# Weighting gathered table rows on ScalarE and adding them on TensorE in a language-model tower

## The chip, the core and the metric

The kernel runs on one core of one Trainium2 chip. The metric is the device time of one execution in microseconds (us), as the median over runs of the same kernel on the same chip. One more execution was taken with the hardware profiler on, and all rows of the trace below come from it. The engines are named as in the trace: PE (TensorE, matmul), PEld (its weight load), DVE (VectorE), ACT (ScalarE), POOL (GpSimd), SP (the queue that issues plain DMAs).

## The reference

The reference is a small language model tower over 8 sequences of 512 tokens with width 64: a byte encoder, a windowed attention, a mixture of experts, a second attention, and a last layer that reads a large table by product keys. The change touches the last two, cut here to what matters. All shapes are float32; in the run they are 8 sequences of 512 tokens.

```python
def _L1_attn_ref(x, Wqkv, bqkv, W0, b0):          # 8 heads of 64
    qkv = x @ Wqkv + bqkv
    q, k, v = jnp.reshape(qkv, (3, b, n, d, h))
    score = jnp.einsum('bnqh,btqh->bnth', q, k) * d ** (-0.5)
    attn = jax.nn.softmax(score, axis=1)
    av = jnp.einsum('bnnh,bnqh->bnqh', attn, v)    # only the diagonal of attn is used
    return av.reshape(b, n, d * h) @ W0 + b0

def _L1_ffn_ref(x, Wq_pk, pk_keys, Wq, keys_table, values_table, Wo):
    q = (x @ Wq).reshape(b, n, HEADS, DIM) * DIM ** (-0.5)
    # product keys: the best 16 of 64 scores twice, the best 16 of the 16*16 sums,
    # their softmax as weights, their places as rows of a table of 8*4096 rows
    kv_scores, indices = _pk(x, Wq_pk, pk_keys)
    ind = indices + offsets[None, None, :, None]
    k = jnp.einsum('bnhk,bnhkd->bnhd', kv_scores, keys_table[ind])    # 16 rows per token and head
    v = jnp.einsum('bnhk,bnhkd->bnhd', kv_scores, values_table[ind])
    sim = jnp.einsum('bihd,bjhd->bhij', q, k)      # causal attention over the sequence
    attn = jax.nn.softmax(jnp.where(causal, sim, neg), axis=-1)
    out = jnp.einsum('bhij,bjhd->bhid', attn, v)
    return out.transpose(0, 2, 1, 3).reshape(b, n, HEADS * DIM) @ Wo
```

For each of 4096 tokens and 8 heads, 16 rows of 128 numbers (64 of a key, 64 of a value) are fetched from the table, each is multiplied by its weight, and the 16 are added. That weighted sum is what the change moves to other engines.

## The kernel before, in words

The program is a chain of four stages, `tower_tok`, `shifted_attention`, `experts_and_projection` and `sequence_pipeline`. Only the last one changes. It holds both layers above and runs them as a pipeline over the sequences. A **round** `c` (from -1 to 8) does three things side by side for three different sequences: the diagonal attention of sequence c+1 (`r.dia`), the table lookup of sequence c (`r.mix`), and the causal attention of sequence c-1 (`r.cau`). A round has 32 **units** `j`. A unit is one head of one **tile** of 128 tokens, so a tile is 8 units and a round is 4 tiles. `rounds` (L1496) writes rounds -1 and 0 out, puts rounds 1 to 6 into a hardware loop of three passes with two rounds each, and writes rounds 7 and 8 out.

Each engine has its own list of instructions, written by hand in the order of the loop over `j`; an engine starts an instruction only after all before it in its list, and engines wait for one another by semaphores (`wait_ge` on the waiting side, `then_inc` on the other).

What each engine does in a unit `j` of a full round, in its order:

- **POOL** (L1714 to L1729) fetches the rows of unit `j`: it waits that the row numbers of the tile are there (`row_ready`) and that the slot is free (`rows_used`), and then issues 16 indirect DMAs, one for each of the 16 rows of every token, of 128 rows of 512 bytes. There are 4 slots (`GSLOTS`), each of 128 x 2048 numbers, so POOL can be 4 units ahead of whoever empties the slots.
- **DVE** (L2089) does, in order: `diagonal_unit(j)`, which finds maximum and diagonal of the scores of the diagonal attention; one of seven pieces of `choose` (L2019), which finds the row numbers and weights of the tile after the current one; `causal_max(j)`; `causal_normalise(j-2)`; and `mix(j)` (L2052). Piece 0 of `choose` (unit 0 of a tile) is a `best8` over 16 groups: 16 MAX8 and 16 pairs of MATCH_REPLACE8 and FIND_INDEX8. Pieces 5 and 6 turn the chosen places into row numbers (`table_rows`), and piece 6 ends with `row_ready` for the next tile. In unit 7 of a tile `diagonal_tile` (L1937) follows, which reads the bank `ps_v` with the values of the diagonal attention.
- **DVE's `mix(j)`** waits for the gathered slot, multiplies it by the weights (L2057, 128 x 2048), reduces it over the 16 rows into `kv` (L2059), and frees the slot (`rows_used`).
- **ACT** (L1849): exponentials of the diagonal scores and of the causal scores (L1869), copy of the transposed probabilities out of `ps_t` (L1878), in units 2 to 5 some copies for the tile chosen next, and in unit 7 a square root with its table load.
- **PE** (L1742): `diagonal_scores(j+1)`, `causal_scores(j+1)`, `causal_transposes(j-1)`, `causal_values(j-2)`, in units 2 to 4 the products for the next choice, in unit 7 four matmuls into `ps_v`, and in unit 1 the output projection of the tile before. At the start of a round with `r.cau` it transposes the keys of the sequence (L1806).
- **SP** loads queries, keys and values of the next sequence (L1693), after it has stored the output of the last one (L1707).

## Time and profile before

| | us |
|---|---|
| median of 3 runs | 8313.63 |
| lowest and highest run | 8234.55, 8321.24 |
| the profiled execution, its own time | 8366.26 |
| its span, first to last instruction | 8364.3 |
| last stage, first gather to last gather | 1649 to 8176 |

| engine | busy us | share of the span |
|---|---|---|
| PE | 2933.1 | 35% |
| DVE | 4634.8 | 55% |
| ACT | 1276.1 | 15% |
| POOL | 4732.9 | 57% |

The shares are averages over four stages with different limits. The last stage takes four fifths of the span, and there the granted TensorE clock is 0.50 of full speed, that is, the level of 1.2 GHz. An idle time in a row is put down to what released the engine: another engine's instruction, a DMA, "issue" where the profile shows nothing it waited for, or "remote" where it found no releaser. A group "A<-B" in a row is output<-input by the names of the program.

### The profile page before, as it was taken

To read this page: it belongs to the slowest core of one execution; us is meant where nothing else is said; L and a number is where in the kernel's file an instruction comes from. 1 tells how busy PE (TensorE), PEld (TensorE's weight loads), DVE (VectorE), ACT (ScalarE), POOL (GpSimd) and SP (SyncE) were. 2 spreads that over 40 slices of the span, in tenths; PEclk is the share of its full clock that TensorE was granted. 3 is DMA by queue.
4 is the path that set the end of the run, shared out by engine and by line. 5 is a ranking of instruction groups with operands and counts; after the bars stand their busy time and mean duration, and the time that the engine had idled before them with its cause. 6 is when DMAs were issued, how large, how long until landed. Compare 5 with 4: busy or idle time off the path is not lost.

```text
span 8364.3 us, 48114 instructions
## 1 busy us (share of the span) xinstructions
PE 2933.1 (35%) x9994; PEld 1849.5 (22%) x9994; DVE 4634.8 (55%) x12390; ACT 1276.1 (15%) x2443; POOL 4732.9 (57%) x4418
## 2 busy tenths in 40 slices
PE   3569989511112222222322332323222322221127
PEld 1247654200001112111211221212111211111126
DVE  4667754555556555555565546655655565555442
ACT  1246743200000001000100010101000100000002
POOL 4135520077776665676665666766756676657670
PEclk7578876555555555555555555555555555555555
DMA  1000012121121111111211121112111211111110
GB/s 23 9 5 5 4 32 79 52 60 44 44 60 41 41 41 46 48 45 41 58 42 40 41 58 41 45 40 58 45 37 40 58 45 40 41 36 46 41 45 8
DMA packets 202975, 339.37 MB, mean 41 GB/s; under 512 B 117359, under 2 KB 117940, under 8 KB 202688
## 3 DMA queue, kind: packets, MB, share of 16 engines
q0 software_dynamic: 135168, 272.90, 13.1%
q1 hardware_dynamic: 67520, 63.39, 2.4%
q8 instruction: 88, 1.44, 0.1%
q14 instruction: 199, 1.63, 0.1%
HBM read 305.60 MB, written 30.43 MB: 40 GB/s over the span
## 4 chain that ended last, share of the span: by engine, by line
DVE 31%; issue 26%; another core or an unknown queue 11%; POOL 9%; PE 3%; ACT 1%; DMA 0%; DVEq 0%; ACTq 0%; POOLq 0%; SPq 0%
POOL sq_rows L1726 9%; DVE sq_kv L2059 8%; DVE sq_rows L2057 5%; DVE sq_is_cand L2014 2%; DVE sq_row_f L2016 2%; DVE sq_is_cand L2012 2%; DVE sq_top_at L1980 2%; DVE sq_sim_rest L1979 2%; DVE sq_d_negmax L1927 1%; DVE sq_top L1976 1%; PE sq_ps_d L1754 1%; DVE sq_top_at L1988 1%; DVE sq_diag_out L1926 1%; DVE sq_best_at L1988 1%
## 5 line engine op out<-in xcount | busy, mean ns | idle before, releaser
L1726 POOL DMA_INDIRECT sq_rows<-in_L_ffn_table,sq_row x4096 | 4256.6, 1039 | 2398.5 <-issue 1251.8
L1765 PE MATMUL sq_ps_c<-sq_kT,sq_qT 64*128 64x128 f32 (+2 forms) x384 | 225.2, 688 | 2332.6 <-ACT sq_prob L1869 1828.1
L2059 DVE TENSOR_REDUCE sq_kv<-sq_rows 128x128 f32<-128x2048 f32 x256 | 921.7, 3601 | 17.8 <-DVE sq_rows L2057 6.5
L1754 PE MATMUL sq_ps_d<-sq_d_q,sq_d_k 64*128 64x512 f32 x512 | 504.2, 1128 | 978.0 <-ACT sq_exp_out L1863 672.6
L1765 PEld LDWEIGHTS sq_ps_c<-sq_kT,sq_qT 64*128 64x128 f32 x384 | 104.8, 315 | 2540.2 <-ACT sq_prob L1869 1919.9
L1869 ACT ACTIVATE sq_prob<-sq_ps_c,sq_c_negmax 128x128 f32<-128x128 f32 (+3 forms) x256 | 134.8, 527 | 3348.0 <-DVE sq_c_negmax L2068 2784.4
L2057 DVE TENSOR_TENSOR sq_rows<-sq_rows,sq_weight 128x2048 f32<-128x2048 f32 x256 | 585.4, 2287 | 95.3 <-DMA sq_rows<-in_L_ffn_table,sq_row 76.6
L952 POOL TENSOR_TENSOR at_psum_p<-at_prob 128x1024 f32<-128x1024 f32 x128 | 301.8, 2358 | 316.8 <-ACT at_prob L903 313.4
L1863 ACT ACTIVATE sq_exp_out<-sq_ps_d,sq_d_bias 128x512 f32<-128x512 f32 x256 | 175.9, 687 | 1909.9 <-DVE sq_d_bias L1930 1352.6
L1754 PEld LDWEIGHTS sq_ps_d<-sq_d_q,sq_d_k 64*128 64x128 f32 x512 | 126.3, 309 | 1144.3 <-ACT sq_exp_out L1863 753.8
L1783 PE MATMUL sq_ps_o<-sq_kv,sq_probT 128*128 128x64 f32 x1280 | 304.7, 404 | 117.9 <-issue 87.7
L816 DVE CUSTOM_DVE_ANT_1 at_att<-at_ps_att,at_bias 128x1024 f32<-128x1024 f32 x256 | 303.2, 1222 | 72.4 <-PE at_ps_att L995 43.5
L1783 PEld LDWEIGHTS sq_ps_o<-sq_kv,sq_probT 128*128 128x128 f32 x1280 | 302.7, 332 | 129.8 <-issue 97.4
L1980 DVE FIND_INDEX8 sq_top_at<-sq_top,sq_sim 128x8 uint32<-128x64 f32 x512 | 115.3, 225 | 361.1 <-issue 361.0
L1979 DVE MATCH_REPLACE8 sq_sim_rest<-sq_top,sq_sim 128x64 f32<-128x64 f32 x512 | 110.0, 215 | 339.7 <-issue 339.7
L2014 DVE TENSOR_TENSOR sq_is_cand<-sq_is_cand,sq_cand_row 128x800 f32<-128x800 f32 x256 | 254.4, 994 | 26.7 <-DVE sq_is_cand L2012 8.8
L903 ACT ACTIVATE at_prob<-at_att,at_negmax 128x2048 f32<-128x2048 f32 x128 | 255.5, 1996 | 72.2 <-DVE at_negmax L819 72.2
L1007 PEld LDWEIGHTS at_ps_pT<-at_ident,at_psum_p 128*128 128x128 f32 x2048 | 257.0, 199 | 40.1 <-issue 34.5
L1766 PE MATMUL sq_ps_c<-sq_kT,sq_qT 64*128 64x128 f32 x512 | 170.8, 435 | 271.1 <-ACT sq_prob L1869 200.1
L1007 PE MATMUL at_ps_pT<-at_ident,at_psum_p 128*128 128x128 f32 x2048 | 264.2, 284 | 0.0
L2016 DVE TENSOR_REDUCE sq_row_f<-sq_is_cand 128x16 f32<-128x800 f32 x256 | 252.4, 986 | 17.3 <-DVE sq_is_cand L2014 6.8
L1926 DVE TENSOR_TENSOR sq_diag_out<-sq_ps_d,sq_ident 128x128 f32<-128x128 f32 x256 | 74.5, 291 | 322.0 <-PE sq_ps_d L1754 236.4
(345 smaller groups left out, 6258.8 us busy)
## 6 DMA issues: line engine op xcount, KB each, us to landing
sq_rows<-in_L_ffn_table,sq_row POOLq DMA_INDIRECT x4096
qkvT<-exp_rows SPq DMA_DIRECT2D x32, 768.0 KB, 3.3
sq_d_q<-qkvT SPq DMA_DIRECT2D x8, 1024.0 KB
sq_d_k<-qkvT SPq DMA_DIRECT2D x8, 1024.0 KB
sq_d_v<-qkvT SPq DMA_DIRECT2D x8, 1024.0 KB
tok_rows<-in_L_tok_hash_rows,tok_idx_now POOLq DMA_INDIRECT x128
tok_chars<-in_x SPq DMA_DIRECT2D x8, 128.0 KB
h<-tok_h_tok SPq DMA_DIRECT2D x8, 128.0 KB, 2.0
```

Of the source, the lines that this page charges most:

```text
L816: dve.tensor_tensor_reduce(att[k][:, 2 * g:2 * g + 2, :], ps_att[g][:, :, :], bias[:, h, 2 * g:2 * g + 2, off:off + T], 1.0, -3.0e38, ALU. ...
L952: pool.tensor_tensor(psum_p[u % 3][:, :, :], prob[u % 2][:, 0:2, :], prob[u % 2][:, 2:4, :], ALU.add).then_inc(S["summed"], 1)
L1007: mm = pe.matmul(ps_pT[:, t * P:(t + 1) * P], psum_p[u % 3][:, j, t * P:(t + 1) * P], ident[:, :], start=(j == 0), stop=(j == NSH // 2 - 1))
L1726: pool.indirect_dma_start(rows[j % GSLOTS][:, k, :], None, w2["table"], bass.IndirectOffsetOnAxis(row[t % 2][:, h, k:k + 1], 0)).then_inc( ...
L1754: pe.matmul(ps_d[u % 2][:, :], d_k[f, h // 2, t * P:(t + 1) * P], d_q[f, h // 2, :], start=True, stop=True).then_inc(S["d_scores"], 1)
L1765: pe.matmul(ps_c[u % 2][:, 0:t * P], q, kT[f, h // 2, 0:t * P], start=True, stop=True)
L1783: mm = pe.matmul(ps_o[:, 0:D], probT[u % 2][:, k * P:(k + 1) * P], kv[1 - r.par][:, k, 1, h, :], start=(k == 0), stop=(k == t))
L1980: s.did(dve.max_index(at[:, g, 0:8], values[:, g, 0:8], source[:, g, :]))
L2014: s.did(dve.tensor_tensor(eq, eq, bc(cand_row[:, h, :], 1, TOPK), ALU.mult))
L2016: s.did(dve.tensor_reduce(row_f[:, h, :], eq, AX.X, ALU.add))
L2057: s.did(dve.tensor_tensor(slot[:, :, :], slot[:, :, :], bc(weight[t % 2][:, h, :], 2, KV), ALU.mult))
L2059: s.did(dve.tensor_reduce(kv[r.par][:, t, :, h, :], slot[:, :, :].rearrange("p j (m c) -> p m c j", m=2), AX.X, ALU.add))
```

## The change

POOL's list keeps its gathers. DVE no longer touches the gathered rows. ACT now takes each slot when it is there and multiplies its 16 rows by their weights in 16 instructions of 128 x 128, in place, with the weight as the `scale` of a copy. PE then adds them: four matmuls with the identity as one operand and 512 columns (4 rows of 128) of the slot as the other, accumulated in the bank `ps_v`. That leaves 4 partial sums of 128 numbers, which DVE reduces from the bank into `kv`. The bank `ps_v` is the one that holds the values of the diagonal attention in unit 7 of a tile, so two more waits order the two uses of it on PE. A slot becomes free for POOL with the last of the four matmuls (`mix_ps`), no longer with DVE's reduce. DVE does the reduce of unit `j-1` at the top of unit `j`, ahead of `diagonal_unit(j)`. The hardware loop over rounds 1 to 6 is gone: all ten rounds are written out, and the registers that held the pass number go with it.

```diff
 def rounds(eng, body):
-    body(Round(None, -1))
-    body(Round(None, 0))
-    with eng.Fori(0, B // 2 - 1) as q:
-        body(Round(q, 1))
-        body(Round(q, 2))
-    body(Round(None, B - 1))
-    body(Round(None, B))
+    for c in range(-1, B + 1):
+        body(Round(c))
...
@@ POOL
-                        held(pool, S["rows_used"], r.at(UN, j + 1), pool_passed)
+                        held(pool, S["mix_ps"], r.at(UN, j + 1), pool_passed)
...
@@ PE
+                    def mix(u):
+
+                        held(pe, S["mix_used"], r.at(UN, u + 1), pe_passed)
+                        if r.dia and u % HEADS2 == HEADS2 - 1:
+                            pe.wait_ge(S["d_vals_used"], r.at(TT, TT + u // HEADS2 + 2))
+                        held(pe, S["rows_weighted"], r.at(UN, u + 1), pe_passed)
+                        slot = rows[u % GSLOTS]
+                        for g in range(TOPK // 4):
+                            mm = pe.matmul(ps_v[:, :], ident[:, :], slot[:, 4 * g:4 * g + 4, :].rearrange("p k c -> p (k c)"), start=(g == 0), stop=(g == TOPK // 4 - 1))
+                        mm.then_inc(S["mix_ps"], 1)
...
                         if j < UN and h == 7 and r.dia:
                             pe.wait_ge(S["d_vals_used"], r.at(TT, TT + t + 1))
+                            if r.mix:
+                                pe.wait_ge(S["mix_used"], r.at(UN, j + 1))
...
+                        if r.mix and j < UN:
+                            mix(j)
...
@@ ACT, at the end of a unit
+                        if r.mix and j < UN:
+                            if h == 0:
+                                held(act, S["weight_ready"], r.at(TT, t + 1), act_passed)
+                            act.wait_ge(gathered[j % GSLOTS], r.at(16 * TOPK * UN // GSLOTS, 16 * TOPK * (j // GSLOTS + 1)))
+                            slot = rows[j % GSLOTS]
+                            for k in range(TOPK):
+                                ins = act.activation(slot[:, k, :], slot[:, k, :], ACT.Copy, scale=weight[t % 2][:, h, k:k + 1])
+                            ins.then_inc(S["rows_weighted"], 1)
...
@@ DVE
                 def mix(r, u):
 
                     t, h = divmod(u, HEADS2)
-                    slot = rows[u % GSLOTS]
-                    dve.wait_ge(gathered[u % GSLOTS], r.at(16 * TOPK * UN // GSLOTS, 16 * TOPK * (u // GSLOTS + 1)))
-                    s.did(dve.tensor_tensor(slot[:, :, :], slot[:, :, :], bc(weight[t % 2][:, h, :], 2, KV), ALU.mult))
-                    s.wait()
-                    s.did(dve.tensor_reduce(kv[r.par][:, t, :, h, :], slot[:, :, :].rearrange("p j (m c) -> p m c j", m=2), AX.X, ALU.add))
-                    s.wait()
-                    dve.sem_inc(S["rows_used"], 1)
+                    dve.wait_ge(S["mix_ps"], r.at(UN, u + 1 + GSLOTS))
+                    dve.tensor_reduce(kv[r.par][:, t, :, h, :], ps_v[:, :].rearrange("p (k m c) -> p m c k", k=4, m=2), AX.X, ALU.add).then_inc(S["mix_used"], 1)
...
                     for j in range(UN + 2):
                         t, h = divmod(j, 8)
+                        if r.mix and 1 <= j <= UN:
+                            mix(r, j - 1)
                         if r.dia and j < UN:
                             diagonal_unit(r, j)
...
-                        if r.mix and j < UN:
-                            mix(r, j)
```

How the order moves is seen on DVE and ACT in two neighbouring units of a full round. On DVE (diagonal maximum, `is` and `best` names are pieces of `choose`), before, from the end of one unit to the start of the next:

```order
3098 L2073 RECIPROCAL sq_c_inv<-sq_c_sums 128x1
3099 L2075 TENSOR_SCALAR sq_out<-sq_ps_o,sq_c_inv 128x64
3100 L2057 TENSOR_TENSOR sq_rows<-sq_rows,sq_weight 128x2048
3101 L2059 TENSOR_REDUCE sq_kv<-sq_rows 128x2x64
3102 L1925 REGISTER_ALU
3103 L1926 TENSOR_TENSOR sq_diag_out<-sq_ps_d,sq_ident 128x128
```

and the same place of the changed kernel:

```order
2861 L2083 RECIPROCAL sq_c_inv<-sq_c_sums 128x1
2862 L2085 TENSOR_SCALAR sq_out<-sq_ps_o,sq_c_inv 128x64
2863 L2070 TENSOR_REDUCE sq_kv<-sq_ps_v 128x2x64
2864 L1941 TENSOR_TENSOR sq_diag_out<-sq_ps_d,sq_ident 128x128
2865 L1942 TENSOR_REDUCE sq_d_negmax<-sq_ps_d 128x1
```

The 128 x 2048 multiply is gone from DVE, and the reduce reads the bank, still ahead of everything of the next unit. On ACT, one unit of the changed kernel is this:

```order
718 L1870 ACTIVATE sq_exp_out,sq_d_sums<-sq_ps_d,sq_d_bias 128x512
719 L1876 ACTIVATE sq_prob,sq_c_sums<-sq_ps_c,sq_c_negmax 128x128
720 L1885 ACTIVATE sq_probT<-sq_ps_t 128x128
721 L1927 ACTIVATE sq_rows<-sq_rows,sq_weight 128x128 x16
722 L1870 ACTIVATE sq_exp_out,sq_d_sums<-sq_ps_d,sq_d_bias 128x512
```

The 16 weightings stand behind the two operations of the causal attention of the unit, both of which were there before. On PE, the unit of the changed kernel ends with the four matmuls (`sq_ps_v<-sq_rows`):

```order
1096 L1746 MATMUL sq_ps_d<-sq_d_q,sq_d_k 128x512
1097 L1757 MATMUL sq_ps_c<-sq_kT,sq_qT 128x256
1098 L1758 MATMUL sq_ps_c<-sq_kT,sq_qT 128x128
1099 L1759 MATMUL sq_ps_c<-sq_future,sq_ident 128x128
1100 L1766 MATMUL sq_ps_t<-sq_ident,sq_prob 128x128 x3
1101 L1775 MATMUL sq_ps_o<-sq_kv,sq_probT 128x64 x3
1102 L1832 MATMUL sq_ps_f<-sq_wsim,sq_xnT 128x512
1103 L1799 MATMUL sq_ps_v<-sq_rows,sq_ident 128x512 x4
```

All rows of PE but the last stood there before, in this order.

## Rows read from the trace of the kernel before

**Rows 1.** Page, part 5: group | busy us, mean ns | idle before, releaser.

```profile
L2059 DVE TENSOR_REDUCE sq_kv<-sq_rows 128x128 f32<-128x2048 f32 x256 | 921.7, 3601 | 17.8 <-DVE sq_rows L2057 6.5
...
L2057 DVE TENSOR_TENSOR sq_rows<-sq_rows,sq_weight 128x2048 f32<-128x2048 f32 x256 | 585.4, 2287 | 95.3 <-DMA sq_rows<-in_L_ffn_table,sq_row 76.6
```

**Rows 2.** POOL's gathers of line L1726: durations ns; its waits (us, times).

```profile
L1726 POOL DMA_INDIRECT sq_rows<-in_L_ffn_table,sq_row x4096: 938/944/3062, 1649.1 to 8175.6; - x196
...
  DVEq L2061: 599.4, 33
  DVEq L2043: 547.3, 17
```

**Rows 3.** Timeline, DVE, one tile: start us, us, group [idle before].

```profile
4188.70 2.28 DVE L2057 TENSOR_TENSOR sq_rows<-sq_rows,sq_weight 128x2048 f32<-128x2048 f32 x1
...
4290.14 2.36 DVE L2057 TENSOR_TENSOR sq_rows<-sq_rows,sq_weight 128x2048 f32<-128x2048 f32 x1 [1.28 <-DMA sq_rows<-in_L_ffn_table,sq_row]
...
4379.11 2.28 DVE L2057 TENSOR_TENSOR sq_rows<-sq_rows,sq_weight 128x2048 f32<-128x2048 f32 x1
```

**Rows 4.** Windows of two piece 0: us, busy PE, PEld, DVE, ACT, POOL, PEclk, DMA.

```profile
3379.00:3387.60 8.60, 2.07 (x2) 0.50 (x2) 8.40 (x81) 0.78 (x2) 0.00 (x0) 0.50 0.00 1
3505.00:3568.50 63.50, 1.59 (x2) 0.02 (x1) 8.61 (x57) 0.00 (x0) 48.06 (x51) 0.50 0.19 53
```

**Rows 5.** Timeline, POOL and DVE, one run of gathers from start to end.

```profile
3887.14 0.94 POOL L1726 DMA_INDIRECT sq_rows<-in_L_ffn_table,sq_row  x1 [23.59 <-DVEq L2043]
...
3912.82 0.09 DVE L1979 MATCH_VALUE_LOAD sq_sim_rest<-sq_top,sq_sim 128x8 f32 x1 [0.47 <-issue]
...
3967.81 0.94 POOL L1726 DMA_INDIRECT sq_rows<-in_L_ffn_table,sq_row  x1 [0.31 <-issue]
...
3977.88 0.69 DVE L2068 TENSOR_REDUCE sq_c_negmax<-sq_ps_c 128x1 f32<-128x512 f32 x1 [2.42 <-remote]
```

**Rows 6.** Timeline, PE and ACT, start of a round while POOL gathers.

```profile
3359.51 1.11 PE L1806 MATMUL sq_ps_t<-sq_ident,sq_kv 128*128 128x128 f32 x4 [10.09 <-issue]
...
3370.06 0.60 ACT L1856 ACTIVATE sq_kT<-sq_ps_t 128x512 f32<-128x512 f32 x1 [10.60 <-remote]
```

**Rows 7.** Groups by form, 2500 to 7400 us: busy us, mean ns | idle before.

```profile
L1869 ACT ACTIVATE sq_prob<-sq_ps_c,sq_c_negmax 128x384 f32<-128x384 f32 x48 | 27.9, 580 | 784.2 <-DVE sq_c_negmax L2068 696.3 <-issue 87.9
...
L1952 DVE TENSOR_REDUCE sq_mid<-sq_weighted 128x64 f32<-128x512 f32 x23 | 23.3, 1012 | 3.9 <-DVE sq_weighted L1947 3.8 <-issue 0.2
L1878 ACT ACTIVATE sq_probT<-sq_ps_t 128x384 f32<-128x384 f32 x48 | 23.1, 480 | 0.0
...
L1902 ACT ACTIVATE sq_weight<-sq_weight 128x128 f32<-128x128 f32 x24 | 7.4, 307 | 0.0
```

**Rows 8.** Timeline, PE, two products with 512 columns behind one another.

```profile
3600.20 2.07 PE L1829 MATMUL sq_ps_f<-sq_wsim,sq_xnT 64*128 64x512 f32 x2
3602.07 1.06 PE L1754 MATMUL sq_ps_d<-sq_d_q,sq_d_k 64*128 64x512 f32 x1
```

**Rows 9.** Windows, before and in the last stage: columns as in rows 4.

```profile
1500.00:1600.00 100.00, 57.55 (x116) 23.07 (x114) 38.81 (x165) 27.71 (x54) 1.09 (x6) 0.50 0.20 72
1649.00:8176.00 6527.00, 1587.32 (x4374) 1012.56 (x4374) 3606.09 (x9860) 569.72 (x1454) 4256.07 (x4096) 0.50 0.18 45
```

**Rows 10.** Timeline, DVE and SP, the joint between rounds 1 and 2.

```profile
3294.18 3.58 DVE L2059 TENSOR_REDUCE sq_kv<-sq_rows 128x128 f32<-128x2048 f32 x1
...
3335.76 0.22 DVE L2083 TENSOR_TENSOR sq_y<-sq_ps_o,sq_c_x 128x64 f32<-128x64 f32 x1 [23.33 <-remote]
...
3339.22 1.39 SPq L1693 DMA_DIRECT2D sq_d_q<-qkvT  x1
...
3352.51 0.01 SPq L1694 DMA_DIRECT2D sq_d_x<-h  x1
...
3387.87 2.28 DVE L2057 TENSOR_TENSOR sq_rows<-sq_rows,sq_weight 128x2048 f32<-128x2048 f32 x1
```

**Rows 11.** Timeline, DVE, the joint between rounds 2 and 3 (the loop's jump).

```profile
4094.55 3.58 DVE L2059 TENSOR_REDUCE sq_kv<-sq_rows 128x128 f32<-128x2048 f32 x1
```

More of the change, by code:

```diff
@@ L1451, with __init__ @@
 class Round:
-    def __init__(self, q, c):
-        self.q, self.c = q, c
+    def __init__(self, c):
+        self.c = c
         self.par = c % 2
-        loop = q is not None
-        self.dia = loop or c < B - 1
-        self.mix = loop or 0 <= c < B
-        self.cau = loop or c >= 1
-        self.early = int(not loop and c < 0)
+        self.dia = c < B - 1
+        self.mix = 0 <= c < B
+        self.cau = c >= 1
+        self.early = int(c < 0)
     def at(self, each, offset):
-        if self.q is None:
-            return each * self.c + offset
-        return 2 * each * self.q + (each * self.c + offset)
+        return each * self.c + offset
     def chosen(self, t):
@@ L1478, in chosen @@
             return t == 2
-        return self.q is not None or 4 * self.c + t + 1 < B * TT
+        return 4 * self.c + t + 1 < B * TT
     def compared(self, t):
@@ L1484, in compared @@
             return t in (1, 2)
-        return self.q is not None or 4 * self.c + t + 2 < B * TT
+        return 4 * self.c + t + 2 < B * TT
     def front_uses(self, t):
@@ L1619, in sequence_pipeline @@
                  "moments_ready std_ready xn_ready f_ps f_used sim_ready sim_used best_centred weight_exp row_ready "
-                 "rows_used q_ready kv_ready c_in c_used c_scores c_max c_probs t_ps t_used o_ps o_used y_ready y_stored")
+                 "weight_ready rows_weighted mix_ps mix_used q_ready kv_ready c_in c_used c_scores c_max c_probs t_ps t_used o_ps o_used y_ready y_stored")
         S = {n: sem(n) for n in names.split()}
         mid_stored = [sem(f"mid_stored{t}") for t in range(TT)]
-        dve_steps, sp_passed, dve_passed, pe_passed, pool_passed = (sem(n) for n in ("dve_steps", "sp_passed", "dve_passed", "pe_passed", "pool_passed"))
+        dve_steps, sp_passed, dve_passed, pe_passed, pool_passed, act_passed = (sem(n) for n in ("dve_steps", "sp_passed", "dve_passed", "pe_passed", "pool_passed", "act_passed"))
         gathered = [nc.alloc_semaphore(f"sq_gathered{k}") for k in range(GSLOTS)]
@@ L1715, in _ @@
             def _(pool):
-                pool.sem_inc(S["rows_used"], GSLOTS)
                 def body(r):
@@ L1740, in _ @@
                 pe.sem_inc(S["o_used"], 1)
+                pe.sem_inc(S["mix_used"], 1)
+                pe.sem_inc(S["mix_ps"], GSLOTS)
                 def body(r):
@@ L2048, in choose @@
                         s.wait()
-                        s.did(dve.tensor_tensor(weight[b][:, :, :], weight[b][:, :, :], bc(wsum[:, :], 2, TOPK), ALU.mult))
-                        s.wait()
+                        dve.tensor_tensor(weight[b][:, :, :], weight[b][:, :, :], bc(wsum[:, :], 2, TOPK), ALU.mult).then_inc(S["weight_ready"], 1)
                 def mix(r, u):
                     t, h = divmod(u, HEADS2)
-                    slot = rows[u % GSLOTS]
-                    dve.wait_ge(gathered[u % GSLOTS], r.at(16 * TOPK * UN // GSLOTS, 16 * TOPK * (u // GSLOTS + 1)))
-                    s.did(dve.tensor_tensor(slot[:, :, :], slot[:, :, :], bc(weight[t % 2][:, h, :], 2, KV), ALU.mult))
-                    s.wait()
-                    s.did(dve.tensor_reduce(kv[r.par][:, t, :, h, :], slot[:, :, :].rearrange("p j (m c) -> p m c j", m=2), AX.X, ALU.add))
-                    s.wait()
-                    dve.sem_inc(S["rows_used"], 1)
+                    dve.wait_ge(S["mix_ps"], r.at(UN, u + 1 + GSLOTS))
+                    dve.tensor_reduce(kv[r.par][:, t, :, h, :], ps_v[:, :].rearrange("p (k m c) -> p m c k", k=4, m=2), AX.X, ALU.add).then_inc(S["mix_used"], 1)
                     if u == UN - 1:
+                        dve.wait_ge(S["mix_used"], r.at(UN, UN + 1))
                         dve.sem_inc(S["kv_ready"], 1)
```

## The prediction, written before the changed kernel was run

> **What bounds the kernel now.** I read the page first, then the waits of POOL's gather line, then the timeline of single tiles, then windows of equal work with and without gathers. The last stage lasts 6527 us for 32 tiles [rows 9], 204 us a tile, and no engine is busy through it. POOL issues 4096 gathers; it waits 599.4 us for DVE to free a slot (L2061) and 547.3 us for row numbers (L2043) [rows 2]. So POOL is not free-running: DVE sets its pace. A tile on DVE falls in two parts [rows 3]. From unit 0's multiply to unit 7's there are seven units in 101.4 us, of which 7 x (2.29 + 3.60) = 41.2 us are multiply and reduce [rows 1], so the rest is 60.2 us. From unit 7's to the next unit 0's it is 89.0 us, 83.1 us without the two. In that last stretch lies piece 0 of `choose`.
>
> Piece 0 is where the time goes. With no gather running it takes 8.6 us for 81 instructions; with gathers it advances by only 57 instructions in 63.5 us, while POOL issues one gather each 63.5/51 = 1.25 us [rows 4]. I call this a **slow stretch**. It starts about 25 us after POOL has started a run (3887.14 to 3912.82) and ends some 10 us after its last gather (3967.81 to 3977.88) [rows 5]. It is not DVE's alone: four transposes that PE starts at 3359.51, normally 1.1 us, release ACT only at 3370.06, and PE issues 8 instructions (4 weight loads, 4 matmuls) for them, so 1.4 us each [rows 6]. Yet in the seven units up to 4290.14 gathers run as well and nothing is slow [rows 3]. What differs is that there DVE's multiply cuts in each 10 to 20 us: a gather of 944 ns then takes up to 3062 ns [rows 2]. I read this as: an undisturbed stream of gathers longer than 25 us slows everybody else until POOL runs out of slots.
>
> **The chain that the change makes.** Before, a unit spent 5.9 us in multiply and reduce, on the engine that had all inputs. Now DVE can't begin unit j+1 before ACT and PE have mixed unit j, and ACT reaches the mix only after `causal_max(j)` of DVE, so nothing overlaps. After DVE's maximum: exponential 0.58 with its accumulator read and probability copy 0.48, together 1.2 us [rows 7]; 16 weightings at 0.307, 4.9 us (the nearest row of the same shape, also SBUF to SBUF [rows 7]); four products with 512 columns at 3602.07 - 3600.20 = 1.87, 7.5 us [rows 8]; DVE's reduce of 512 numbers, 1.0 us (L1952 has the same input size [rows 7]); hand-offs 0.2. `causal_normalise` (0.5) is hidden. Sum 14.3 us for 5.9, so 8.4 more in each unit. ACT's records overlap a little, so a weighting could cost 0.2, and the reduce 0.7: the low end is 12.2; the high end, if nothing overlaps and the two causal operations are of 512 columns, is 15. I take 14.3, since its rows are of the same shapes. In unit 1 ACT's copy for the output projection now stands ahead of the weighting with PE's transposes: 2 us a tile.
>
> What PE and ACT get is cheap for them: PE's busy share in the stage is 24% [rows 9] and grows by 8 x 7.5 us a tile to about half; the two waits on the shared bank cost nothing, since the reduce of unit j-1 is ahead of all of unit j. The granted clock is 0.50 in the stage, and also in a stretch where PE is busy 57.55 of 100 us [rows 9], so I cost the matmuls at 1.2 GHz.
>
> **The tile without slow stretches.** Pieces of seven units 60.2; unit 0 without its slow stretch 83.1 - 63.5, plus 6 that were left of piece 0, minus 9 of catching up, 17; projection 2; chain 8 x 14.3 = 114. That is 193 us. To it comes the joint between two rounds: the loads of the next sequence start 3.5 us after the last output (3335.76 to 3339.22) and take 13.3 us to issue [rows 10], 28 us with the last values and projection ahead and landing behind. Before, this lay under the slow stretch: from the last reduce of a round to the first multiply of the next it took 3387.87 - 3297.76 = 90.1 us, against 83.1 between two tiles of one round [rows 3, 10]. Now it is exposed, 7 us a tile. So 200 us, 4 less than before: without the term that follows this would be a small gain.
>
> **The slow stretch of the new kernel.** Row numbers come in unit 6; call this R. POOL has then been idle and has two slots free (units 4 and 5 are mixed), a third when unit 6 is mixed at R+15, so it gathers three units back to back, 60 us at 1.25, with no multiply of DVE to break the stream. Without slowing, unit 7 would be mixed at R+44: 15, then unit 7 and `diagonal_tile` with ACT's square root and the transpose, 15, then weighting and matmuls. The slow stretch sets in at R+25, in the middle of `diagonal_tile`. What is left are a dozen DVE, some 18 PE and 20 ACT instructions in one chain; at 1.4 us they don't finish before POOL stops for want of a slot at R+60; with 8 us of catching up and the matmuls, unit 7 is mixed at R+76. That is 32 us a tile. Piece 0 follows while POOL gathers a single unit and is quick, 8.6 us. From there POOL has one slot at a time: 20 us of gathers, then a pause of 2 to 8 us until the next mix; the pauses are about as long as what DVE's multiply used to cost POOL, so mostly no slow stretch; I add 6 us a tile. Ends: 0, if the stream has to be of another kind, and 45 + 6 x 8 = 93, if all 35 us plus 10 are lost and each later unit is slowed as well.
>
> Unrolling: the joint with the loop's jump took 4188.70 - 4098.13 = 90.6 us, the one without 90.1 [rows 3, 10, 11]. Three jumps, so 1.5 us in all: zero.
>
> **Sum.** 200 + 32 + 6 = 238 us a tile against 204, 32 tiles: +1090 us. On the profiled execution's own 8366: 9455. It lies 53 us above the median of 8314, so **9400 us**. This case's own range: from the chain at 12.2 with 33 us of slow stretches, 215 us a tile, to the chain at 15 with 60 us, 266 us a tile; that is 8670 to 10300.
>
> **Rivals.**
> 1. *No slow stretch, faster.* The stretch may need a longer run than 60 us (for it: in rows 3 POOL ran 95 us without one; against it: rows 5, where it came after 25 us although two multiplies lay at the start of that run), a tile is 200 us, or 183 with the chain at 12.2, from 8190 down to 7640. The new kernel wins as soon as a tile loses less than 4 us in slow stretches. Chance 0.17. The Trainium skill, GPSIMD Engine Reference, section Specifications, says that GpSimd shares its SBUF interfaces with VectorE and is held up by DVE instructions with two SBUF inputs; the multiply is one, and the 3062 ns agree. By this rule alone the removal frees POOL; a tile would be 8 x 20 us of gathers and 16 of waiting, 176 us, or 7420. The chain above forbids that.
> 2. *Slow throughout.* Each later unit carries 16 ACT and 32 PE instructions of the mix; at 1.4 us they fill POOL's whole 20 us and the pause comes late. A tile of 280 to 290 us gives 10700 to 11100. For it: in rows 6 PE alone is slow. Against it: POOL stops after each unit. Chance 0.12.
> 3. *TensorE rises to 2.4 GHz* with the added work: 3.7 us less a unit, 30 a tile, 8450. Against it the 57% row. Chance 0.07.
>
> The forecast keeps 0.64. A measurement of this kernel can tell about 1% from no change. Below 8231: most of rival 1, 0.16. Within 1%: 0.06. Above: 0.78. For 8 in 10 the range takes the forecast, rival 3, and the near half of rival 1, and leaves out rival 2 and the rest: 7950 to 10500.
>
> **What would show it.** The weighting line at 4.9 us a unit and the four matmuls at 7.5, PEclk 0.50. DVE's largest idle time ahead of the reduce out of `ps_v`, released by PE, 12 to 13 us a unit. POOL waiting on PE for slots far longer than 599 us. Piece 0 at 9 to 20 us in most tiles. A slow stretch from 25 us after row numbers came, with `diagonal_tile` and ACT's weighting in it. Wrong would be: POOL with few waits, piece 0 still at 60 to 70 us, or a unit of less than 12 us between maximum and reduce.

## The result, and the profile of the changed kernel

The changed kernel takes 9744.68 us (median of 10 runs, 9721.85 to 9762.73), the kernel before in the same comparison 8327.43 us (10 runs, 8234.55 to 8395.39). The ratio is 1.1727, with a 95% interval of 1.1688 to 1.1767: 1417 us slower. The forecast was 9400 us.

The page of the changed kernel: busy time and shares of the engines, the granted clock in 40 slices, the chain that ended last, and groups of the changed lines (group | busy us, mean ns | idle before, releaser).

```profile
PE 3751.3 (38%) x12042; PEld 2043.1 (21%) x12042; DVE 3261.3 (33%) x12134; ACT 2479.4 (25%) x6539; POOL 4356.8 (45%) x4418
...
PEclk7588865665566666666666656665656666666665
...
issue 25%; DVE 19%; another core or an unknown queue 18%; PE 14%; ACT 8%; DMA 1%; SPq 0%; DVEq 0%; ACTq 0%
...
L1716 POOL DMA_INDIRECT sq_rows<-in_L_ffn_table,sq_row x4096 | 3880.5, 947 | 4163.8 <-DVEq L2058 1543.6
L1799 PE MATMUL sq_ps_v<-sq_rows,sq_ident 128*128 128x512 f32 x2048 | 1524.4, 913 | 4346.5 <-ACT sq_rows L1927 3453.2
...
L1927 ACT ACTIVATE sq_rows<-sq_rows,sq_weight 128x128 f32<-128x128 f32 x4096 | 1221.1, 390 | 7.1
L2070 DVE TENSOR_REDUCE sq_kv<-sq_ps_v 128x128 f32<-128x512 f32 x256 | 177.1, 692 | 2981.0 <-PE sq_ps_v L1799 1721.4
```

VectorE lost what was to be taken from it: the multiply and the wide reduce [rows 1], 585.4 + 921.7 us, are now one reduce of 177.1 us. But it sits idle for 2981.0 us ahead of that reduce, 11.6 us a unit, where before it sat idle for 95.3 + 17.8 us ahead of the two. A gather fell from a mean of 1039 ns to 947 ns, and POOL waits far longer, for row numbers (L2058) above all. Its rows still come in time: ACT sat idle for only 7.1 us in all ahead of the weightings (L1927). No engine is over half busy; a quarter of the last chain is "issue", time in which an engine waited for nothing that the profile shows.

The stage in one window (us, then busy us of PE, PEld, DVE, ACT, POOL, then PEclk, DMA share, GB/s):

```profile
1700.00:9600.00 7900.00, 2401.66 (x6424) 1214.53 (x6424) 2237.40 (x9543) 1759.59 (x5520) 3838.16 (x4052) 0.62 0.15 37
```

A tile of the changed kernel takes 254.1 us: its reduce of unit 32 starts at 2663.97 and that of unit 224 at 8763.35, 24 tiles later. Taken in the same way (units 32 to 224, from multiply to multiply), a tile of the kernel before takes 207.8 us.

How a slow stretch looks now is seen on DVE and POOL in unit 7 of tile 12 (start us, us, engine, group [idle before <-releaser]):

```profile
4839.90 0.95 POOL L1716 DMA_INDIRECT sq_rows<-in_L_ffn_table,sq_row  x1 [52.02 <-DVEq L2058]
...
4857.47 0.17 DVE L1959 TENSOR_TENSOR sq_d_attn<-sq_d_attn,sq_d_sums 128x8 f32<-128x8 f32 x1
4874.31 0.69 DVE L1962 TENSOR_TENSOR sq_weighted<-sq_ps_v,sq_d_attn 128x512 f32<-128x512 f32 x1 [16.68 <-remote]
...
4877.73 0.32 DVE L1984 TENSOR_SCALAR sq_xn<-sq_mid,sq_moments,sq_std 128x64 f32<-128x64 f32 x1
4898.68 0.95 POOL L1716 DMA_INDIRECT sq_rows<-in_L_ffn_table,sq_row  x1 [0.30 <-issue]
4900.14 0.69 DVE L2070 TENSOR_REDUCE sq_kv<-sq_ps_v 128x128 f32<-128x512 f32 x1 [22.10 <-remote]
```

The row numbers came at 4839.9, and POOL issued 48 gathers until 4899.6. `diagonal_tile` stood for 16.7 us at L1962 although PE's records show its four products begun at 4853.62. PE's four products of the mix were over at 4892.4, yet the reduce that waited for them ran only at 4900.14, half a microsecond after the last of the 48 gathers.

### The profile page after: what moved, and what is told of

The parts are those of the page before. It is cut to its first block, busy times and chain, and to the rows that moved or that the text cites. A ratio compares the mean times of both kernels' runs of the same rounds, so it can differ in the third digit from the quotient of the medians.

```text
span 9756.7 us, 54024 instructions
## 1 busy us (share of the span) xinstructions
PE 3751.3 (38%) x12042; PEld 2043.1 (21%) x12042; DVE 3261.3 (33%) x12134; ACT 2479.4 (25%) x6539; POOL 4356.8 (45%) x4418
## 3 DMA queue, kind: packets, MB, share of 16 engines
q0 software_dynamic: 135168, 272.90, 11.6%
## 4 chain that ended last, share of the span: by engine, by line
issue 25%; DVE 19%; another core or an unknown queue 18%; PE 14%; ACT 8%; DMA 1%; SPq 0%; DVEq 0%; ACTq 0%
PE sq_ps_v L1799 10%; ACT sq_rows L1927 7%; DVE sq_is_cand L2029 2%; DVE sq_row_f L2031 2%; DVE sq_is_cand L2027 2%; DVE sq_kv L2070 1%; DVE sq_d_negmax L1942 1%; DVE sq_top_at L1995 1%; DVE sq_sim_rest L1994 1%; DVE sq_c_negmax L2078 1%; DVE sq_top_at L2003 1%; DMA sq_d_x<-h 1%; PE sq_ps_d L1746 1%; DVE sq_top L1991 1%
## 5 line engine op out<-in xcount | busy, mean ns | idle before, releaser
L1716 POOL DMA_INDIRECT sq_rows<-in_L_ffn_table,sq_row x4096 | 3880.5, 947 | 4163.8 <-DVEq L2058 1543.6
L1799 PE MATMUL sq_ps_v<-sq_rows,sq_ident 128*128 128x512 f32 x2048 | 1524.4, 913 | 4346.5 <-ACT sq_rows L1927 3453.2
L1799 PEld LDWEIGHTS sq_ps_v<-sq_rows,sq_ident 128*128 128x128 f32 x2048 | 591.8, 304 | 5157.2 <-issue 5157.2
L1927 ACT ACTIVATE sq_rows<-sq_rows,sq_weight 128x128 f32<-128x128 f32 x4096 | 1221.1, 390 | 7.1
L2070 DVE TENSOR_REDUCE sq_kv<-sq_ps_v 128x128 f32<-128x512 f32 x256 | 177.1, 692 | 2981.0 <-PE sq_ps_v L1799 1721.4
L1746 PE MATMUL sq_ps_d<-sq_d_q,sq_d_k 64*128 64x512 f32 x512 | 309.8, 730 | 79.9 <-DMA sq_d_x<-h 44.2
L2027 DVE TENSOR_TENSOR sq_is_cand<-sq_cand_id,sq_best_at_f 128x800 f32<-128x800 f32 x256 | 251.4, 982 | 0.0
L1775 PE MATMUL sq_ps_o<-sq_kv,sq_probT 128*128 128x64 f32 x1280 | 192.5, 287 | 149.7 <-issue 77.1
L2083 DVE RECIPROCAL sq_c_inv<-sq_c_sums 128x1 f32<-128x1 f32 x256 | 40.1, 157 | 589.2 <-remote 469.7
L1775 PEld LDWEIGHTS sq_ps_o<-sq_kv,sq_probT 128*128 128x128 f32 x1280 | 184.6, 213 | 151.4 <-issue 149.8
L346 POOL DMA_INDIRECT tok_rows<-in_L_tok_hash_rows,tok_idx_now x128 | 129.3, 1010 | 173.1 <-DVE tok_idx_now L361 133.7
L1885 ACT ACTIVATE sq_probT<-sq_ps_t 128x128 f32<-128x128 f32 (+3 forms) x256 | 110.1, 430 | 278.4 <-remote 193.0
```

The source lines that it names most:

```text
L1716: pool.indirect_dma_start(rows[j % GSLOTS][:, k, :], None, w2["table"], bass.IndirectOffsetOnAxis(row[t % 2][:, h, k:k + 1], 0)).then_inc( ...
L1746: pe.matmul(ps_d[u % 2][:, :], d_k[f, h // 2, t * P:(t + 1) * P], d_q[f, h // 2, :], start=True, stop=True).then_inc(S["d_scores"], 1)
L1775: mm = pe.matmul(ps_o[:, 0:D], probT[u % 2][:, k * P:(k + 1) * P], kv[1 - r.par][:, k, 1, h, :], start=(k == 0), stop=(k == t))
L1799: mm = pe.matmul(ps_v[:, :], ident[:, :], slot[:, 4 * g:4 * g + 4, :].rearrange("p k c -> p (k c)"), start=(g == 0), stop=(g == TOPK // 4 ...
L1927: ins = act.activation(slot[:, k, :], slot[:, k, :], ACT.Copy, scale=weight[t % 2][:, h, k:k + 1])
L2027: s.did(dve.tensor_tensor(eq, bc(cand_id[:, :], 1, TOPK), bc(best_at_f[:, h, :], 2, CANDS), ALU.is_equal))
```

## The experiments

The forecast's theory has two parts: the mix is now one chain over three engines with nothing beside it, and a dense stream of gathers slows every other engine. Its rivals: the stream is not to blame, or the chain is not, or the unrolling has a share. Each experiment was compared with the kernel before on its own chip (chip 4 for 1 to 4, 3 for 5 to 8, 11 for 9 to 11, 6 for 12). There the kernel before took 8575 to 8672 us, not the 8327 of the result, and the ratios below are against those times. Tiles are taken as above from units 32 to 224. The changed kernel as it stands was timed only in the comparison of the result, so whatever is set against it crosses chips, and 3 to 4% can lie in that. The kernel before shows where such a difference sits: its tile is 207.8 us in the result's trace and 217.8 in experiment 1, and the means of units 3 and 4, which a slow stretch holds, are together 13 us longer there, while units 1, 2, 6 and 7 agree to some 0.2 us. In the diffs here `unrolled` stands for the kernel before with its rounds written out.

**1. The unrolling alone.**

```diff
-    with eng.Fori(0, B // 2 - 1) as q: ...
+    for c in range(-1, B + 1):
+        body(Round(None, c))
```

> The kernel before with its rounds written out and nothing else changed. My theory gives the unrolling nothing, since in the trace of before the joint with the loop's jump took 90.6 us and the one without 90.1: ratio 0.99 to 1.01 of the kernel before, 8245 to 8410 us. The rival, that longer instruction lists or the missing register arithmetic matter: below 0.99 or above 1.01, and then up to a part of the 1417 us between the two kernels is the unrolling's.

Measured: 8614.84 us for 8574.88, ratio 1.003 (0.9979 to 1.0081). The unrolling is worth nothing that can be measured: it could hide at most 0.8%, some 70 of the 1417 us, so the change's cost lies in the mix. The Trainium skill, "Runtime: NRT & Kernel Launch", section Instruction fetch mechanics, holds that a taken branch to a place outside the instructions already fetched stalls the engine, and that kernels therefore prefer full unrolling; the few jumps of this loop in 8 ms don't show it here.

**2. A pause after each unit's gathers, in the changed kernel**, and **3. in the kernel before** (unrolled).

```diff
 held(pool, S["mix_ps"], r.at(UN, j + 1), pool_passed)
+done = r.c * UN + j
+if done:
+    pool.wait_ge(gathered[(j - 1) % GSLOTS], 16 * TOPK * ((done - 1) // GSLOTS + 1))
 for k in range(TOPK):
```

> The changed kernel, in which POOL waits, before the first gather of a unit, until the gathers of the unit before have landed: a pause of about 2 us after each 16 gathers in place of 0.3 us. Theory (an unbroken stream of gathers slows the other engines): the slow stretches go or shrink, which take about 60 us of the 254 us of a tile; 9745 - 32 x 50 = 8100 us, range 7800 to 8600. Rival (the long units have another cause, the chain through ScalarE and TensorE alone or a fixed wait): nothing changes, 9650 to 9850 us, or it gets slower by the three pauses ahead of a pacing unit, up to 9950 us.

Measured: 9682.83 us, ratio 1.1308 (1.1235 to 1.138); the tile 253.3 us. The changed kernel gained next to nothing in time (9744.68 and 254.1 us in the result); the ratio fell from 1.1727 because the kernel before is slower on this chip. Its unit 7 fell from a median of 52.8 to 35.6 us, but unit 0 rose from 44.7 to 58.7: the slow stretch moved to a later unit, and did not go.

> The kernel before with its rounds written out, and the same pause of POOL after each unit. Theory: piece 0 of the choice takes 9 to 15 us in place of about 64, so a tile loses some 50 of its 204 us, but POOL then sets the pace: 8 units of 20 + 2 us and a wait for row numbers, 180 to 190 us a tile, 7600 to 7900 us in all. Rival: piece 0 stays at 60 us or more and the time within 1% of the kernel before, 8240 to 8410 us, or above it because POOL loses 14 us a tile.

Measured: 8055.85 us, ratio 0.9416 (0.9352 to 0.948); the tile 198.2 us for 217.8 in the kernel of experiment 1 on the same chip. Piece 0 fell from about 69 us to between 9 and 45 in all tiles but one. So a pause of 1.8 us (idle of POOL between units, 0.3 before) weakens the slow stretches and does not end them. That it weakens them speaks for the stream as the cause; I had expected far more of so short a pause, and both expectations were too hopeful.

**4. The reduce later in DVE's list.**

```diff
                     for j in range(UN + 2):
-                        if r.mix and 1 <= j <= UN:
-                            mix(r, j - 1)
                         if r.dia and j < UN:
                             diagonal_unit(r, j)
 ...
                             causal_max(r, j)
+                        if r.mix and 1 <= j <= UN:
+                            mix(r, j - 1)
```

> The changed kernel with one step of VectorE's list moved: the reduce out of the shared bank for unit j-1 stands behind the causal maximum of unit j, no longer at the top of unit j. Theory (nothing overlaps between VectorE and the mix on ScalarE and TensorE, 11.6 us of idle time ahead of each reduce): the diagonal unit, the piece of the choice and the maximum, 6 to 8 us, now run under the mix, so a tile loses 45 to 60 us of 254: 7850 to 8300 us. Where POOL, which gets its slots sooner, then streams longer and slows more: 8300 to 9000. Rival (the chain isn't what holds a unit; the gathers, the row numbers or TensorE's own order are): 9300 us or more.

Measured: 9060.33 us, ratio 1.0597 (1.0521 to 1.0673), the tile 231.7 us. The idle time ahead of the reduce fell from 2981.0 to 1104.5 us. That is 1876 us less waiting there, but a tile is only 22 us shorter, some 720 us in 32 of them; the time lies just above the 8300 to 9000 us that I had expected if POOL streamed longer. The medians of units 5 and 6 fell from 26.5 and 27.4 us to 17.6 and 12.1, while unit 7 rose from 52.8 to 63.4 and unit 2 from 17.8 to 40.1. So the chain holds a unit outside the slow stretches, and what the overlap wins there the slow stretches take back in large part. It is still slower than before.

**5. and 6. Without the stream**: one gather in a unit, in the changed kernel and in `unrolled`. Both leave out the fetch of the other 15 rows.

```diff
-for k in range(TOPK):
+for k in range(TOPK if r.c * UN + j < GSLOTS else 1):
     pool.indirect_dma_start(...)
...
-...wait_ge(gathered[j % GSLOTS], r.at(16 * TOPK * UN // GSLOTS, 16 * TOPK * (j // GSLOTS + 1)))
+...wait_ge(gathered[j % GSLOTS], 16 * TOPK + 16 * ((r.c * UN + j) // GSLOTS))
```

> The changed kernel with one gather in a unit in place of 16 (left out: the fetch of the other 15 rows; all weightings, matmuls and reduces are as in the changed kernel). It measures the chain alone. Theory: with no stream there is no slow stretch, a tile takes what the engines' lists need, 190 to 205 us of the 254, so the whole 9745 - 32 x 55 = 8000 us, range 7700 to 8200. Rival (the chain itself is longer than I made it, the stream adds little): a tile over 225 us, above 8800 us. Rival (the chain is shorter): a tile under 175 us, below 7200 us.

> The kernel before, rounds written out, with one gather in a unit (left out: the fetch of the other 15 rows; multiply and reduce are whole). Theory: VectorE's own work and the joints, about 101 + 89 - 55 = 135 to 150 us a tile of 204: 6300 to 6700 us. The difference from the changed kernel without its stream is then the price of the chain alone, 50 to 65 us a tile, 1600 to 2100 us. Rival (gathers only hide in other waits): 7500 us or more.

Measured: 7110.08 us (ratio 0.8241, 0.818 to 0.8301) and 5687.02 us (0.6592, 0.6543 to 0.664). These two, which ran on one chip, give the account:

| tile, us | with 16 gathers | with one | the stream's part |
|---|---|---|---|
| before | 207.8 | 123.9 | 83.9 |
| changed | 254.1 | 174.4 | 79.7 |
| difference | 46.3 | 50.5 | -4.2 |

The change costs 50.5 us a tile with no stream at all, within the 50 to 65 that I had expected. The stream costs both kernels some 80 us a tile, 40% of the tile of the kernel before. Its column mixes chips: the tiles with 16 gathers are of the result's chip, those with one are of chip 3. The kernel before in the form of experiment 7, on chip 3 too, has a tile of 219.1 us, which would make its stream's part 95.2; the changed kernel was not run there. So the -4.2 is not resolved, while the 50.5 stands. The stream's part is slowed work and not rows that come late: in the changed kernel ACT hardly waited for rows (7.1 us in all), and in the kernel before DVE waited 76.6 us in all for them [rows 1]. Both expected times were too high: either kernel is quicker without its gathers than I had thought, because the stream's share was larger. One unit of the changed kernel without the stream, DVE, ACT and PE:

```profile
3847.69 0.42 DVE L2078 TENSOR_REDUCE sq_c_negmax<-sq_ps_c 128x1 f32<-128x256 f32 x1
...
3848.15 0.47 ACT L1876 ACTIVATE sq_prob<-sq_ps_c,sq_c_negmax 128x256 f32<-128x256 f32 x1 [2.62 <-DVE sq_c_negmax L2078]
...
3848.61 0.38 ACT L1885 ACTIVATE sq_probT<-sq_ps_t 128x256 f32<-128x256 f32 x1
3848.88 0.60 ACT L1902 ACTIVATE sq_qT<-sq_ps_f 128x512 f32<-128x512 f32 x1
3849.59 4.78 ACT L1927 ACTIVATE sq_rows<-sq_rows,sq_weight 128x128 f32<-128x128 f32 x16
3854.51 5.24 PE L1799 MATMUL sq_ps_v<-sq_rows,sq_ident 128*128 128x512 f32 x8 [8.09 <-ACT sq_rows L1927]
...
3859.80 0.69 DVE L2070 TENSOR_REDUCE sq_kv<-sq_ps_v 128x128 f32<-128x512 f32 x1 [11.29 <-PE sq_ps_v L1799]
```

ACT's two causal operations, a copy of queries (L1902) that this unit has ahead of the mix, 16 weightings, four products (x8 in the records), and DVE idle for 11.29 us until the last of them: that is the serial chain, and each link starts within 0.2 us of the one before.

**7. Fewer signals.** In `unrolled`, piece 0 and piece 3 raise DVE's step semaphore only after the last MAX8 and after the last pair, in piece 0 twice in place of 48 times.

```diff
 for g in range(groups):
-    s.did(dve.match_replace(...))
-    s.did(dve.max_index(...))
+    dve.match_replace(...)
+    ins = dve.max_index(...)
+s.did(ins)
```

> The kernel before, rounds written out, in which piece 0 and piece 3 of the choice raise VectorE's step semaphore only with the last instruction of a group, in piece 0 twice in place of 48 times. In the trace of before, VectorE's slow instructions there start 1.3 us apart. Theory S (in a stream it is the semaphore signals that come slowly): piece 0 falls from about 64 us to 10 to 20 us; POOL then sets the pace and the time is 7600 to 8200 us. Theory I (each instruction is slowed, with a signal or without): piece 0 stays at 60 us or more, the time within 1% of the kernel before.

Measured: 8612.98 us, ratio 0.9933 (0.9877 to 0.9989), the tile 219.1 us for 217.8 in experiment 1. Piece 0 stayed at 66 to 69 us in most tiles. A window inside such a piece (columns as above), and six instructions of it, of which not one raises a semaphore:

```profile
4403.00:4463.00 60.00, 2.99 (x7) 1.29 (x6) 8.51 (x58) 0.00 (x0) 45.37 (x49) 0.50 0.21 53
```

```profile
4419.78 0.23 DVE L1976 FIND_INDEX8 sq_top_at<-sq_top,sq_sim 128x8 uint32<-128x64 f32 x1 [1.30 <-issue]
4421.18 0.09 DVE L1975 MATCH_VALUE_LOAD sq_sim_rest<-sq_top,sq_sim 128x8 f32 x1 [1.17 <-issue]
4422.58 0.22 DVE L1975 MATCH_REPLACE8 sq_sim_rest<-sq_top,sq_sim 128x64 f32<-128x64 f32 x1 [1.31 <-issue]
4423.98 0.09 DVE L1976 MATCH_VALUE_LOAD sq_top_at<-sq_top,sq_sim 128x8 f32 x1 [1.18 <-issue]
4424.68 0.23 DVE L1976 FIND_INDEX8 sq_top_at<-sq_top,sq_sim 128x8 uint32<-128x64 f32 x1 [0.61 <-issue]
4426.08 0.09 DVE L1975 MATCH_VALUE_LOAD sq_sim_rest<-sq_top,sq_sim 128x8 f32 x1 [1.17 <-issue]
```

They start 0.70 or 1.40 us apart without any signal. Theory S fell: it is not the signals that are slow, and the profile shows nothing that these instructions waited for.

**8. A thinner stream in the changed kernel.**

```diff
     pool.indirect_dma_start(...)
+    if k % 2 == 1:
+        pool.wait_ge(S["paced"], (r.c * UN + j) * (TOPK // 2) + k // 2)
+        pool.iota(pace[:, :], [[1, 448]], base=0, channel_multiplier=0).then_inc(S["paced"], 1)
```

> The changed kernel with an iota of 128 x 448 on POOL after each second gather, so that a gather is issued each 1.7 to 1.9 us in place of 1.25. Theory (it is the density of the stream): no slow stretches or short ones, although a run of gathers is longer; a unit takes 29 us to gather, a tile 230, of which the row numbers' wait still hides part; 8700 to 9500 us, and piece 0 of the choice at 9 to 20 us, unit 7 at 30 us or less. Rival (it is only how long POOL streams): the slow stretches last longer with the runs, 10000 us or more.

Measured: 7781.83 us, ratio 0.9027 (0.896 to 0.9095), the tile 187.3 us. The expectation had the iota too long; POOL's rows show it (0.52 us), and piece 0 of tile 14 stands in the window below them:

```profile
4072.75 0.52 POOL L1721 IOTA sq_pace<- 128x448 int32 x1
4073.43 0.95 POOL L1717 DMA_INDIRECT sq_rows<-in_L_ffn_table,sq_row  x1 [0.16 <-issue]
4074.68 0.94 POOL L1717 DMA_INDIRECT sq_rows<-in_L_ffn_table,sq_row  x1 [0.31 <-issue]
4075.63 0.52 POOL L1721 IOTA sq_pace<- 128x448 int32 x1
4076.32 0.95 POOL L1717 DMA_INDIRECT sq_rows<-in_L_ffn_table,sq_row  x1 [0.16 <-issue]
```

```profile
4099.20:4108.60 9.40, 0.34 (x4) 0.20 (x2) 8.58 (x81) 0.78 (x2) 7.81 (x11) 0.65 0.20 50
```

Two gathers in 2.88 us in place of 2.50, so one each 1.44 us for 1.25, and the slow stretches are gone: piece 0 runs its 81 instructions in 9.4 us beside gathers, unit 7 has a median of 20.2 us for 52.8, unit 0 of 24.3 for 44.7. POOL now sets the pace: its 16 gathers take 22.4 us and the next ones start 0.7 us later, 8 x 23.1 = 185 us a tile, and in the middle of the stage it is never idle for more than 0.3 us ahead of a gather. POOL issues the same 4096 gathers, each two of them 0.4 us later, and the whole takes 20% less time (7781.83 us for 9744.68 in the result; 23% by the two ratios to the kernel before). This kernel is quicker than the changed kernel and than the kernel before.

**9. to 11. The same in the kernel before**: the iota after each second gather, after each fourth, and a short one (128 x 8) after each second.

> The kernel before, rounds written out, with the iota of 128 x 448 on POOL after each second gather, as in the paced changed kernel, where it took 0.52 us and made a unit's gathers 22.4 us with 0.7 us to the next unit. Theory (the stream's density slows every engine, in both kernels alike): piece 0 of the choice takes 9 to 15 us in place of 69, VectorE's tile needs 124 us by the run with one gather, so POOL sets the pace with 8 x 23.1 = 185 us a tile: about 7700 us, within 2% of the paced changed kernel. Rival (the stretch in this kernel is another one, bound to VectorE's big multiply): piece 0 over 40 us, 8300 us or more.

Measured: 8188.47 us, ratio 0.9442 (0.9406 to 0.9477), the tile 199.3 us. Piece 0 took 8.5 to 16 us in every tile, as expected of the stream; the time missed the 7700 us that I had expected, for the reason given below.

> The kernel before, rounds written out, with the same iota after each fourth gather only: 16 gathers take 16 x 1.25 + 4 x 0.38 = 21.5 us. If this is thin enough to keep the other engines fast: 8 x 21.8 = 174 us a tile, 7350 us. If the slow stretches come back: piece 0 over 30 us in most tiles and 7700 to 8300 us.

Measured: 8021.36 us, ratio 0.9242 (0.9206 to 0.9278), the tile 193.0 us.

> The kernel before, rounds written out, with an iota of only 128 x 8 (0.13 us in the trace of before) after each second gather: as many breaks of the stream as with the long iota, hardly any time. Theory D (what counts is the time between gathers): the stretches stay, piece 0 over 30 us, 8200 us or more. Theory B (any other instruction of POOL between gathers breaks the stream): piece 0 at 9 to 15 us, POOL's 8 x 20.5 = 164 us a tile and 7000 to 7200 us.

Measured: 8673.43 us, ratio 1.0014 (0.9969 to 1.0059), the tile 221.3 us, piece 0 at 57 to 68 us in most tiles. The short iotas (0.15 us each) break the stream as often as the long ones. But they hardly thin it: four gathers take 5.04 us with them for 5.00 without, 5.78 with the long ones in experiment 8. They change nothing. So theory B fell, and the time between gathers is what counts, as theory D has it. After each fourth gather (four in 5.40 us) is half enough: piece 0 takes 12 to 24 us in most tiles and 48 to 62 in eight.

Experiment 9 has the other half of the answer. Here too POOL sets the pace (the medians of the units are 24.8 to 25.3 us), yet a tile is 12 us slower than in the changed kernel with the same iotas. Gather durations (min/median/max ns) of the changed and of the kernel before, both paced, and a gather of the latter that met a multiply of DVE (5034.03 to 5036.32):

```profile
L1717 POOL DMA_INDIRECT sq_rows<-in_L_ffn_table,sq_row x4096: 941/947/1777, 1647.2 to 7605.7; - x196
```

```profile
L1722 POOL DMA_INDIRECT sq_rows<-in_L_ffn_table,sq_row x4096: 940/947/3051, 1644.6 to 8021.5; - x196
...
5034.45 2.69 POOL L1722 DMA_INDIRECT sq_rows<-in_L_ffn_table,sq_row  x1 [0.31 <-issue]
```

The means are 958 and 1060 ns, 0.102 x 128 = 13 us a tile: the whole difference, read from POOL's own records, so that the two chips don't matter. The multiply on DVE held that gather for 1.7 us. The Trainium skill, GPSIMD Engine Reference, section Specifications, lists contention between the two engines for DVE instructions with two SBUF inputs, and this trace agrees. So what the change takes from DVE is worth 12 us a tile, but only where POOL sets the pace.

**12. All of it**: the changed kernel with the reduce as in experiment 4, the 16 weightings at the start of ACT's unit, and the iota after each fourth gather.

```diff
 @@ ACT: the block of the 16 weightings moved ahead of the diagonal exponential
 @@ POOL
+    if k % 4 == 3:
+        pool.wait_ge(S["paced"], ...)
+        pool.iota(pace[:, :], [[1, 448]], base=0, channel_multiplier=0).then_inc(S["paced"], 1)
```

> The changed kernel with the reduce of unit j-1 behind the causal maximum of unit j, ScalarE's 16 weightings at the start of a unit ahead of the diagonal exponential, and the iota of 128 x 448 on POOL after each fourth gather. Theory: POOL is the bound, with no multiply of VectorE to hold it: 21.5 us and 0.3 us of step for a unit, 174 us a tile, 7300 to 7500 us, below both kernels and below the paced changed kernel. Rival (the thinner pause is not enough for lists that depend on one another across three engines): tiles over 195 us with units over 35 us, 7900 us or more.

Measured: 8233.97 us, ratio 0.957 (0.9519 to 0.9621), the tile 201.7 us. The rival won. The medians of units 0, 1 and 6 are 8.2, 10.3 and 6.9 us, so the chain can be hidden well, but unit 7 has a median of 83.9 us and piece 0 took 67 to 71 us in many tiles. One window inside (as above):

```profile
4244.00:4304.00 60.00, 2.82 (x13) 1.52 (x11) 6.92 (x46) 2.06 (x3) 46.41 (x54) 0.56 0.18 48
```

DVE gets 46 instructions in 60 us. The pace of experiment 8 with this order was not run; by the POOL rows of experiment 8 it could not get below some 185 us a tile.

## Why the prediction was right, and where it was off

The sign, the range and both parts of the mechanism held; the size was 345 us low. By the forecast's own measure, first to last gather over 32 tiles, a tile went from 204 us to 247.4 (7916.7 / 32), against 238 forecast. That 9 is the remainder of two larger errors of opposite sign, so that the sum came so near is in part luck. They are seen in the middle tiles.

- **The chain.** Forecast 14.3 us a unit for 5.9, low end 12.2. The tile without a stream was 123.9 us before, 76.7 without 8 x 5.9. The changed one has 174.4 - 76.7 = 97.7 us for eight chains: 12.2 us. This takes everything else in the tile as unchanged. The weightings took 4.8 us for 4.9, the reduce 0.69 for 1.0, and the four products 5.1 to 6.7 us for 7.5.
- **The clock.** That last difference is the clock. It had been 0.50 in the stage [rows 9] and I held it there. The mean grant was 0.62, and 0.67 without the stream, so between the two levels of 1.2 and 2.4 GHz. In the products that start at 4845.61 PE had been idle for 18.65 us. The granted clock is 0.51 over their first 4.8 us and 1.00 in their last 0.8, and the first five of the seven steps between the eight records are 0.85 to 0.98 us, the last two 0.56 and 0.43: the clock rises within the four products. So rival 3 came true in part, and the chain with it stayed at the forecast's own low end. PE's busy share was 30% (2401.66 of 7900), not half.
- **The tile without slow stretches.** Forecast 200 us, measured 174.4: the chains 17 less, and the rest 9 less: the seven units that took 101.4 us in [rows 3] take 97.4 in the kernel before without the stream (sum of the medians), and by difference some 5 us lay in what I set for unit 0, the projection and the joint.
- **The slow stretch: the step that was mis-sized.** Forecast 32 us in unit 7 and 6 us for all else, 38; measured 79.7 (on two chips, see the table). The 32 was right as a difference: unit 7 has a mean of 52.0 us with the stream and 19.8 without. Its two ends were not: unit 7 was mixed at a median of R+65 for the R+76 of the forecast and would without the stream have been at about R+32 for R+44, and the stretch began earlier (in tile 12 DVE stood from R+17.6, not R+25). POOL's run was as forecast, three units in 59.7 us in most tiles. The step that failed is the other term, "I add 6 us a tile": it was 49. Units 0 to 4 lose 18, 3, 6, 13 and 9 us. I had thought that POOL would take one slot at a time, 20 us of gathers and a pause that comes before the others are slowed. But POOL begins unit 3 of the new tile only 6.5 us after the long run over units 0 to 2, and its pauses before units 5 and 6 are 3.7 and 0.3 us (medians), so that 4, 5 and 6 run almost as one. Beside these runs the units 0, 3 and 4 are slow. I read it as a slow stretch making the next one, since it leaves several slots free at once; no run tested that by itself.
- **The kernel before.** I gave its slow stretches 55 us (63.5 - 8.6) and some at the joint. They are 83.9, or 95.2 on chip 3. So the forecast had them fall by some 17 us or more, and the table has 4.2; with 95.2 it would be 15.5 if the changed kernel kept its 254.1 us there, which was not run. What is shown is that the change's cost is the chain's: 50.5 us a tile with no stream in either kernel, times 32 is 1616 us, more than the whole 1417. On the result's chip a tile is 46.3 us longer, times 32 is 1480, near the 1392 us between the two profiled spans (the first and last tiles differ).
- **Piece 0** was to take 9 to 20 us in most tiles. That did not hold: 14 of the 32 lie in 8.5 to 20 us. It took 8.5 to 40 us in tiles 6 to 29, and 41 to 85 in tiles 1 to 5 and the last two.
- **Idle ahead of the reduce**: 12 to 13 us forecast, 11.6 measured. **POOL's waits on PE for slots**: 1191.6 us for the 599.4 it had waited for DVE. **Unrolling, shared bank**: nothing, as costed; experiment 1 shows the first, and for the second PE's four products of unit 7 (L1842) waited 5.5 us in all for the reduce.
- **The freed POOL against the chain.** The part of rival 1 in which POOL is freed of DVE's multiply would have given 7420 us. The gain is there (12 us a tile between experiments 8 and 9) but lay hidden under the chain and the stream, as argued; with the stream thinned it shows.

## What to carry to other kernels

Work moved off a busy engine onto two idle ones gains nothing while the new links stand in line with what the old engine goes on to do; it was a gain here only once another engine, POOL, set the pace (experiment 8 against 9). When every engine is under 60% busy and the profile shows idle time that nothing released, look at what else runs in those windows; here the best step was to issue the same gathers more slowly. Both kernels with the suspected stream left out cost two runs and give the price of the chain, and with the whole kernels on the same chip they would give that of the stream.

## What the runs showed of the hardware that was not expected

- Beside a long run of gathers one each 1.25 us, DVE's instructions started 0.70 or 1.40 us apart (experiment 7), and PE and ACT were held in [rows 6]. At one each 1.44 us (0.52 us of other POOL work after each second) it doesn't happen; with 0.15 us after each second it does, and with 0.52 after each fourth it does in part. The share of the DMA engines in the slow window of experiment 7 is 0.21, and 0.20 in the quick one of experiment 8: their busy share is not the cause. In that slow window of 60 us the DMA records have a single packet of instruction fetch, which took 0.57 us, so late packets of that kind don't account for 58 instructions that each came late. What it is, is open.
- Not every instruction is hit. ACT's 16 weightings took 4.8 us in all 256 units of the changed kernel, slow stretch or not; in experiment 4, seven of the 256 took 8.6 to 18.6 us. That instructions which reached the engine during its wait are safe would explain it, but no run tested it.
- The multiply of two SBUF operands on DVE held a gather for about 1.7 us (experiment 9), eight times a tile.
